# Sampling stage of a deformable convolution: the running sum of corners held in PSUM, halves of a tap in turns

**Profile.** How to read it: one execution, slowest core, us unless ns; L and a number is a source line. 1 busy time by engine, 2 the same in 40 slices (tenths; PEclk the granted TensorE clock), 3 DMA queues, 4 the chain that set the end, 5 groups by cost and what they waited for, 6 DMA issues and landing times.

```text
span 5505.4 us, 86073 instructions
## 1 busy us (share of the span) xinstructions
PE 4701.7 (85%) x26800; PEld 3377.7 (61%) x26800; DVE 4464.0 (81%) x7769; ACT 1824.0 (33%) x4174; POOL 3422.4 (62%) x2585
## 2 busy tenths in 40 slices
PE   6996889788899688978889978897888997889788
PEld 6883458444788344844478834484447883459444
DVE  7995879688799587958779958795878995879587
ACT  1113551255111355025511135402551113550354
POOL 5884763376588475347658847534765875753475
PEclk9998999899899899989989989998998998989899
DMA  1006970599000797059900079705980007960697
GB/s 39 0 0 254 379 293 0 193 390 354 20 0 0 269 380 276 0 209 375 353 20 0 0 272 385 269 0 214 386 343 14 0 10 283 381 251 0 246 386 300
DMA packets 334237, 1038.25 MB, mean 189 GB/s; under 512 B 36441, under 2 KB 104873, under 8 KB 330924
## 3 DMA queue, kind: packets, MB, share of 16 engines
q0 software_dynamic: 254592, 924.96, 44.3%
q1 hardware_dynamic: 79404, 110.44, 5.8%
HBM read 968.08 MB, written 67.19 MB: 188 GB/s over the span
## 4 chain that ended last, share of the span: by engine, by line
issue 25%; DVE 23%; PE 22%; POOL 15%; DMA 10%; ACT 3%; DVEq 1%; POOLq 0%; SPq 0%; ACTq 0%
POOL ARENA L400 13%; PE PS L897 11%; DMA ARENA<-sampling_scratch,IDXS 9%; DVE AB L1045 7%; DVE AB L1178 5%; DVE DW L1045 4%; PE PS L787 3%; PE PS L859 3%; DVE ARENA L1045 2%; PE PS L775 1%; ACT XG L478 1%; PE PS L800 1%; DVE ST L959 1%; ACT AB L573 1%; DMA ARENA<-sampling_scratch,IDX 1%
## 5 line engine op out<-in xcount | busy, mean ns | idle before, releaser
L400 POOL DMA_INDIRECT ARENA<-sampling_scratch,IDXS x1728 | 1904.0, 1102 | 665.3 <-issue 475.2
L1178 DVE SCALAR_TENSOR_TENSOR AB<-ARENA,WS,AB 128x256 f32<-128x256 f32 x4752 | 1932.4, 478 | 454.6 <-ACT AB L576 386.9
L859 PE MATMUL PS<-AB,DW 128*128 128x512 f32 (+1 forms) x4032 | 1756.6, 583 | 374.8 <-ACT AB L591 374.3
L859 PEld LDWEIGHTS PS<-AB,DW 128*128 128x128 f32 x4032 | 744.6, 206 | 1119.9 <-issue 678.1
L573 ACT ACTIVATE AB<-ARENA,WS 128x256 f32<-128x256 f32 x1728 | 781.1, 500 | 1079.4 <-DMA ARENA<-sampling_scratch,IDXS 1076.8
L366 POOL TENSOR_TENSOR LW<-ARENA,AB 118x1792 f32<-118x1792 f32 x112 | 364.2, 3252 | 319.0 <-ACT AB L506 181.8
L837 PEld LDWEIGHTS PS<-SH,AB 128*128 128x128 f32 x2592 | 330.2, 143 | 317.5 <-issue 215.1
L591 ACT ACTIVATE AB<-PS 128x512 f32<-128x512 f32 (+1 forms) x1008 | 481.4, 527 | 129.2 <-PE PS L848 68.2
L837 PE MATMUL PS<-SH,AB 128*128 128x128 f32 x2592 | 437.8, 278 | 91.1 <-DVE AB L1178 91.1
L1045 DVE TENSOR_TENSOR ARENA<-ARENA,PS 118x1792 f32<-118x1792 f32 x224 | 441.2, 2008 | 1.7 <-ACT ARENA L484 1.7
L1045 DVE TENSOR_TENSOR AB<-ARENA,PS 118x1792 f32<-118x1792 f32 x224 | 441.1, 2008 | 0.0
(11 more groups left out here) (112 smaller groups left out, 5877.4 us busy)
## 6 DMA issues: line engine op xcount, KB each, us to landing
sampling_scratch<-ARENA SPq DMA_DIRECT2D x88, 512.0 KB
ARENA<-sampling_scratch,IDXS POOLq DMA_INDIRECT x1728, 6.1
DW<-in_dcn_wt SPq DMA_DIRECT2D x8, 2304.0 KB, 8.5
XC<-in_x SPq DMA_DIRECT2D x28, 448.0 KB, 7.6
out<-XC SPq DMA_DIRECT2D x28, 448.0 KB, 6.4
LW<-in_dyn_wt SPq DMA_DIRECT2D x4, 2304.0 KB, 8.5
sampling_scratch<-ARENA SPq DMA_DIRECT2D x16, 256.0 KB
sampling_scratch<-ARENA SPq DMA_DIRECT2D x8, 384.0 KB
```

Source lines behind the costliest of these rows:

```text
L400: pool.indirect_dma_start(out=QUAD[r][t], out_offset=None, in_=quads, in_offset=bass.IndirectOffsetOnAxis(ap=IDXS[:, odd, t * TAPS + k:t * ...
L859: last = pe.matmul(PS[:, 4 + 2 * odd + oh, 0:n], DW[:, h, k * C + oh * P:k * C + (oh + 1) * P], SAMPT[(odd + k) % 2][h][:, 0:n], start=(k ...
L1178: last = dve.scalar_tensor_tensor(out=acc, in0=QUAD[k % RING][t][:, (c + 1) * C:(c + 2) * C], scalar=WS[:, odd, c + 1, t * TAPS + k:t * TA ...
```

**Old kernel.**

| | before |
|---|---|
| time, median of 3 | 5484.86 us |
| profiled execution, time | 5507.16 us |
| its span | 5505.4 us |
| mean granted TensorE clock | 0.939 |
| PE busy | 4701.7 us (85%) |
| DVE busy | 4464.0 us (81%) |
| ACT busy | 1824.0 us (33%) |
| POOL busy | 3422.4 us (62%) |

**Computes.**

```python
# nine taps k; offsets and mask come from a small 3x3 convolution of x
h_im, w_im = base_y + off_y, base_x + off_x
y0, x0 = floor(h_im), floor(w_im)
lh, lw = h_im - y0, w_im - x0
hh, hw = 1 - lh, 1 - lw
sampled = hh*hw*gather(y0, x0) + hh*lw*gather(y0, x0+1) \
        + lh*hw*gather(y0+1, x0) + lh*lw*gather(y0+1, x0+1)
sampled = sampled * mask
out = einsum('nckhw,ock->nohw', sampled, weight)
```

**Patch.** Corner 0 is written by ScalarE straight into PSUM (ACC, one bank for each half of a tap); VectorE adds corners 1 and 2 there and writes the sum with corner 3 to SAMP in SBUF. Each half of a tap is worked to its end before the other begins, with a semaphore count for each operation. ScalarE scales one tap ahead instead of two, each half after the last corner of that half in the tap before. The split of the last tile is gone. Transposes go to one PSUM bank a half, and ScalarE copies each half with one operation. SAMP has two buffers instead of three.

```diff
-STEPS = 3 * HALF
+HSTEPS = 3 * HALF
+STEPS = 2 * HSTEPS
...
-SPLIT = GT - 1
-AB_WORDS = RING * (GT + 1) * C + 2 * CH * GPX
+AB_WORDS = RING * GT * C + 2 * CH * GPX + 128
...
+        ACC = [[PS[0:QP, half, t * C:(t + 1) * C] for t in range(HALF)] for half in range(2)]
+        TURNED = [PS[:, 2 + half].rearrange("p (h n) -> p h n", h=CH) for half in range(2)]
...
 # GpSimd, before the gathers of a half
-                                pool.wait_ge(corners, at + g * (TAPS * STEPS) + ((k - RING) * STEPS + STEPS - 1 + half))
+                                pool.wait_ge(corners, at + g * (TAPS * STEPS) + ((k - RING) * STEPS + (half + 1) * HSTEPS))
...
 # ScalarE
+                    act.wait_ge(corners, at + g * (TAPS * STEPS) + ((k - 1) * STEPS + (half + 1) * HSTEPS))
+                    act.wait_ge(quad_in[k % RING][half], b * (2 * N_QUAD[half]) + which * N_QUAD[half]
+                                + g * (TAPS // RING * HALF * 16) + (k // RING + 1) * (HALF * 16))
+                    for i in range(HALF):
+                        t = half * HALF + i
+                        last = act.activation(ACC[half][i], QUAD[k % RING][t][:, 0:C], ACT.Copy,
+                                              scale=WS[:, odd, 0, t * TAPS + k:t * TAPS + k + 1])
+                    last.then_inc(corner0, 1)
...
+                def evacuate(g, k, odd, half):
+                    act.wait_ge(sampt_ps, halves + g * (TAPS * 2) + (k * 2 + half + 1))
+                    n = HALF * QP
+                    act.activation(SAMPT[(odd + k) % 2][:, :, half * n:(half + 1) * n], TURNED[half], ACT.Copy)\
+                       .then_inc(sampt_ready, 1)
...
                 def group(g, odd, more=True):
                     for k in range(TAPS):
-                        if k + 2 < TAPS:
-                            scale0(g, k + 2, odd)
-                        elif more:
-                            scale0(g + 1, k + 2 - TAPS, 1 - odd)
-                        else:
-                            scale0_rest(k + 2 - TAPS)
-                        evacuate(g, k, odd)
+                        for half in range(2):
+                            if k + 1 < TAPS:
+                                scale0(g, k + 1, odd, half)
+                            elif more:
+                                scale0(g + 1, 0, 1 - odd, half)
+                            elif half == 0:
+                                scale0_rest(0)
+                            evacuate(g, k, odd, half)
...
 # TensorE, turn()
                     for half in range(2):
-                        pe.wait_ge(corners, at + g * (TAPS * STEPS) + (k * STEPS + STEPS - 1 + half))
+                        pe.wait_ge(corners, at + g * (TAPS * STEPS) + (k * STEPS + (half + 1) * HSTEPS))
+                        pe.wait_ge(sampt_ready, halves + g * (TAPS * 2) + ((k - 1) * 2 + half + 1 + 2))
                         for h in range(CH):
...
+                            for i in range(HALF):
+                                last = pe.transpose(TURNED[half][:, h, i * QP:(i + 1) * QP],
+                                                    SAMP[(odd + k) % 2][half * HALF + i][:, h * P:(h + 1) * P], IDENT)
+                        last.then_inc(sampt_ps, 1)
...
 # VectorE
+                def corner(c, acc, samp, quad, weight):
+
+                    return dve.scalar_tensor_tensor(out=acc if c < 3 else samp, in0=quad[:, c * C:(c + 1) * C],
+                                                    scalar=weight, in1=acc, op0=ALU.mult, op1=ALU.add)
...
-                    for n in range(STEPS):
-                        c, half = divmod(n, 2)
...
+                    for half in range(2):
+                        dve.wait_ge(corner0, halves + g * (TAPS * 2) + (k * 2 + half + 1))
+                        done = at + g * (TAPS * STEPS) + (k * STEPS + half * HSTEPS)
+                        for n in range(HSTEPS):
+                            c, i = divmod(n, HALF)
+                            t = half * HALF + i
+                            if c > 0:
+
+                                dve.wait_ge(corners, done + (n - 1))
+                            corner(c + 1, ACC[half][i], SAMP[(odd + k) % 2][t], QUAD[k % RING][t],
+                                   WS[:, odd, c + 1, t * TAPS + k:t * TAPS + k + 1]).then_inc(corners, 1)
```

More of the change, by code:

```diff
@@ L148, in build @@
         PROD += [dw[:, 0:K * C], dw[:, K * C:2 * K * C], lw[:, 0:K * C]]
[L149 to L154, removed]
+        SAMP = [[AB[0:QP, (r * GT + t) * C:(r * GT + t + 1) * C] for t in range(GT)] for r in range(2)]
+        o = 2 * GT * C
+        SAMPT = [AB[:, o + r * CH * GPX:o + (r + 1) * CH * GPX].rearrange("p (h n) -> p h n", h=CH) for r in range(2)]
         N9 = NQ * TAPS
@@ L225, in build @@
         N_CALL = len(CALLS)
-        N_SCALED = NFULL * TAPS * HALF + TAPS
+        N_HALF = NFULL * TAPS * 2 + TAPS
         N_BASE = 22 * 16
@@ L421, in gather @@
                     if k < RING:
-                        pool.wait_ge(corners, at + (NFULL * TAPS - RING + k) * STEPS + (STEPS - 1))
+                        pool.wait_ge(corners, at + (NFULL * TAPS - RING + k) * STEPS + HSTEPS)
                     else:
@@ L466, in _ @@
             act.sem_inc(pool_prod, 2)
+            act.sem_inc(sampt_ready, 2)
             act.wait_ge(weights_in, 16 * N_W)
@@ L562, in stage_weights, with scale0 @@
                        .then_inc(w_staged, 1)
-                def scale0(g, k, odd):
-                    if k == 0:
+                at = stage_at(b, which)
+                halves = b * (2 * N_HALF) + which * N_HALF
+                def scale0(g, k, odd, half):
+                    if k == 0 and half == 0:
                         act.wait_ge(w_staged, b * (2 * NFULL) + g + (which * NFULL + 1))
                         settle(act)
[L569 to L578, removed]
@@ L580, in scale0_rest @@
+                    last.then_inc(corner0, 1)
                 def scale0_rest(k):
+                    if k == 0:
+                        act.wait_ge(corners, at + (NFULL * TAPS - 1) * STEPS + HSTEPS)
+                    else:
+                        act.wait_ge(corners, at + NFULL * TAPS * STEPS + k * 3)
                     act.wait_ge(quad_in[k % RING][0], b * (2 * N_QUAD[0]) + which * N_QUAD[0]
                                 + NFULL * (TAPS // RING * HALF * 16) + (k // RING + 1) * 16)
-                    act.activation(SAMP[k % RING][0][0:REST], QUAD[k % RING][0][0:REST, 0:C], ACT.Copy,
+                    act.activation(ACC[0][0][0:REST], QUAD[k % RING][0][0:REST, 0:C], ACT.Copy,
@@ L594, in group, with evacuate_rest @@
+                def evacuate_rest(k):
+                    act.wait_ge(sampt_ps, halves + (NFULL * TAPS * 2 + k + 1))
+                    act.activation(SAMPT[k % 2][:, :, 0:REST], TURNED[0][:, :, 0:REST], ACT.Copy).then_inc(sampt_ready, 1)
                 def group(g, odd, more=True):
                     for k in range(TAPS):
-                        if k + 2 < TAPS:
-                            scale0(g, k + 2, odd)
-                        elif more:
-                            scale0(g + 1, k + 2 - TAPS, 1 - odd)
-                        else:
-                            scale0_rest(k + 2 - TAPS)
@@ L602, in group @@
-                        evacuate(g, k, odd)
+                        for half in range(2):
[6 more added lines that the diff above has]
+                            evacuate(g, k, odd, half)
                         if k == 4 and more:
                             stage_weights(g + 1, 1 - odd)
+                act.wait_ge(conv_out, b * (2 * NG) + (which + 1) * NG)
@@ L606, in deform @@
                 stage_weights(0, None)
-                scale0(0, 0, 0)
-                scale0(0, 1, 0)
+                for half in range(2):
+                    scale0(0, 0, 0, half)
                 with act.Fori(0, NFULL // 2 - 1) as i:
@@ L614, in deform @@
                 for k in range(TAPS):
-                    if k + 2 < TAPS:
-                        scale0_rest(k + 2)
-                    evacuate(NFULL, k, 0, REST)
+                    if k + 1 < TAPS:
+                        scale0_rest(k + 1)
+                    evacuate_rest(k)
             def upper_parts(b):
@@ L824, in deform @@
                 pe.wait_ge(pix_ready, b * (2 * NBANK) + (which + 1) * NBANK)
-                def tap(g):
-                    return b * (2 * NG * TAPS) + g * TAPS + which * NG * TAPS
+                halves = b * (2 * N_HALF) + which * N_HALF
                 def turn(g, k, odd):
                     for half in range(2):
-                        pe.wait_ge(corners, at + g * (TAPS * STEPS) + (k * STEPS + STEPS - 1 + half))
+                        pe.wait_ge(corners, at + g * (TAPS * STEPS) + (k * STEPS + (half + 1) * HSTEPS))
+                        pe.wait_ge(sampt_ready, halves + g * (TAPS * 2) + ((k - 1) * 2 + half + 1 + 2))
                         for h in range(CH):
[L834 to L842, removed]
```

(28 more changed lines are left out.)

**Estimate beforehand.** The prediction took GpSimd's gathers to bound the sampling stages at 5.51 us a tap. From 5485 us it took 40 us of slot waits and added 16 us of hand-overs: 5461 us, range 5390 to 5565 us.

**After the run.** Faster: a run takes 2.3% less time than it did.

The changed kernel took 5360.13 us (median of four runs, 5350.71 to 5369.49), against 5487.2 us for the kernel before in the same series: ratio 0.9766, 95% interval [0.9741, 0.9792], some 127 us less.

What follows compares the result with a forecast made beforehand.

Steps and rivals of the forecast that it cites:

- What set the pace before: Sampling stages, 432 full taps: GpSimd's four gathers a tap set the pace, each 1102 ns plus 0.275 us of issue.
- 5.51 us a tap, "which no part of the change touches": GpSimd's gathers in the sampling stages: 4 x 1.377 = 5.51 us a tap, taken as unaffected by the change.
- the 190 us of idle time: GpSimd idle before gathers: 190.1 us, 0.44 us a tap, taken as waits for VectorE to free a gather slot.
- The earlier release of a slot's first half: Gather slots: loop between freed slots shortens some 2.5 us in three taps, saving 5 us a stage, 40 us in all.
- VectorE's twelve operations with an operand in PSUM: VectorE, each tap: twelve corner operations instead of eleven, PSUM operand no dearer, 5.17 us together, under GpSimd's 5.51 us.
- The hand-overs: ScalarE, VectorE and TensorE wait on each other more often, short taps at stage ends most: 2 us a stage, 16 us.
- The way to the other side: PSUM writes cost 0.03 us more, hand-overs idle 0.2 us a tap; VectorE paces at 5.73 us, 5550 us total; slower 0.30.

**Why the prediction missed.**

The forecast was 5461 us, 0.4% less than before, in a range from 5390 to 5565 us; the time was 5360.13 us, against 5487.2 us for the kernel before.

**What set the pace before: right in kind, too small in size.** The forecast held that GpSimd's gathers set the pace, at 4 x (1.102 + 0.275) = 5.51 us for one tap (the four gathers of one of the nine filter positions). The 0.275 us are too few: of the 0.305 us that stand idle before nearly every gather, the profile puts some down to VectorE. With 0.305 us the sum is 5.63 us; measured were 5.67 to 5.88 us. For the same reason the 190 us of idle time that the forecast took for waits for a free slot are some 140 us.

**5.51 us a tap, "which no part of the change touches": the step that failed.** The forecast took the mean of 1102 ns for a cost of the gather instruction, which the change leaves alone. It was 0.94 us and a wait inside. While VectorE ran operations with two tensor inputs in SBUF, many gathers were held, each until 0.81 to 0.84 us after the end of one of VectorE's operations: one for 9.53 us under a run of 25 operations in the kernel before, while the median gather took 0.94 us. With the sum in PSUM a corner operation reads only one tensor from SBUF, and all gathers but one take less than 1.05 us, 938 ns in the mean. That is the main cause of the gain: with the running sum alone put back in SBUF, the changed kernel took 5670.63 us instead of 5360.13 us and its gathers 1199 ns; with only the second input read from SBUF (which leaves out the running sum) and everything still written where it was, 5675.85 us and 1227 ns. The Trainium skill, "SBUF — State Buffer", section "Who interferes with whom", says that a VectorE instruction with two SBUF inputs contends with a GpSimd instruction that reads SBUF, the second input coming through a read interface that the two engines share, and that one with at most one SBUF input, outside the modes that use two ports, doesn't. A gather reads its indices (IDXS) from SBUF, so by that rule the change frees GpSimd, and the traces agree. That page of the Trainium skill, section "Summary: rules for kernel authors", has the second of the two to issue blocked until the first finishes; here the measurement differs both ways, as a gather was held over a whole run of instructions, and others under such a run took 0.94 us.

**Why it is 127 us and not the 283 us that the gathers lost.** The next limit came first, and it was near: in a stretch of 150 us the kernel before moved 379 GB/s and the changed one 395 GB/s, with the 16 DMA engines busy for a share of 0.99 and 1.01 of the time (a packet counts in full for the stretch in which it starts, so the share can pass 1). The transfers of a tap (4 x 128 rows of 4 KB, 2.097 MB) take about 5.1 us at the 404 to 413 GB/s of the steady stretches and 5.26 us at the 399 GB/s that a first stage has in the mean; a tap took 5.23 to 5.28 us there. That the bytes set the pace is shown by leaving a quarter of them out, which took the kernel to 5207.28 us, 266 us under the kernel before in that series (5473.55 us) instead of 127 us, while shortening VectorE's work by 11 us in a window of 150 us, by leaving most of one corner out of two tiles, took the whole kernel to 5349.48 us, 11 us less. The end of each stage, where nine short gathers serve the last 64 pixels, cost 4.5 us more, and that too is for the most part the bytes: 4.1 us of it fall between the first and the fourth short gather, which wait for the last full taps, and with a quarter of the bytes left out these three intervals take 12.5 us instead of 18.0 us (13.9 us before the change).

**The earlier release of a slot's first half: mechanism right, size near by luck.** It was put at 40 us, half of the waits for slots within the stages. Those waits were hardly there: in a stretch of 240 us the 16 gaps put down to VectorE were 5.6 us, 0.35 us each, nearly all the ordinary 0.305 us. In the changed kernel, where gathers are short and slots are waited for, releasing the first half only with the whole tap costs 31 us (5390.74 us).

**VectorE's twelve operations with an operand in PSUM: right.** 12 x 0.406 + 0.3 = 5.17 us a tap was forecast as under the pace. In a row they take 0.415 us, and with the bytes lightened VectorE's pace shows as 5.09 us a tap.

**The hand-overs: no sign of their 16 us.** The forecast charged 2 us a stage for engines that wait on each other more often, the short taps at a stage's end most. From the fourth short gather of a stage to the ninth, where these hand-overs alone count, it takes 13.5 us instead of 13.1 us, some 4 us in eight stages. Within the full taps no run tells them apart.

**The way to the other side** (0.03 us more for each write to PSUM, and VectorE as the pacer at 5550 us) did not happen: 484 ns against 478. Its 5.73 us a tap was set against a tap of some 5.58 us before; that tap measured 5.73 us.

**What to carry to other kernels.**

When VectorE and GpSimd work side by side, look where VectorE's two tensor inputs lie: moving one to PSUM took the holds out of GpSimd's gather instructions, 1102 to 938 ns in the mean, though the VectorE operation itself cost the same. An idle gap is worth the same look: 0.30 us before every gather is no wait for the engine that the profile names. A mean duration of an instruction that ought to be constant is worth a look at its single values; 0.94 us in most rows, 1.22 in others and 9.53 in a few is a wait written down as work. And before counting a freed engine's whole saving, find the next limit: here the DMA engines, nearly full already (a share of 0.99 before and 1.01 after), took about half of it.

**What was not expected of the hardware.**

- A GpSimd gather is not just delayed by the one VectorE instruction that it meets: it was held for 9.53 us under 25 instructions in a row and for 11.9 us in the kernel with the sum back in SBUF. Yet others pass: of the 1061 gathers of the kernel before that began and ended while VectorE worked without a pause, 633 took at most 1.05 us. Every gather over 1.05 us in that kernel ends 0.81 to 0.84 us after the end of a VectorE operation; why some are held and others aren't was not settled.
- Twelve operations a tap with two SBUF inputs, in turns, hold GpSimd more (1199 ns) than eleven interleaved ones (1102 ns). So without PSUM the rest of the change costs 3.4% (5670.63 against 5484.03 us).
- A run of gathers of 4 KB rows reached a steady 404 to 413 GB/s on one core. The second stage of each image is slower than the first (5.37 to 5.43 against 5.23 to 5.28 us a tap), and about equal to it with three quarters of the bytes. The trace shows why: it moves other bytes beside the gathers. The changed kernel's queues from 1075 to 1316 us, in the first image's second stage (packets, MB, share of 16 engines), and what was issued there:

```profile
q0 software_dynamic: 25159, 91.61, 96.1%
q1 hardware_dynamic: 2512, 4.24, 4.6%
...
out<-XC SPq DMA_DIRECT2D x5, 448.0 KB, 7.7
XC<-in_x SPq DMA_DIRECT2D x5, 448.0 KB
```

The rate is 399 GB/s in all, as it is from 530 to 760 us in the first stage, where the gathers have it to themselves. The 4.24 MB of stored output and next input take 10.6 us of it, 0.24 us for each of the 44 taps. In the last image, where no next input is fetched, they are 2.29 MB, and its second stage has the shortest tap of the four, 5.37 us.
